# A Mamba and FP4 FFN layer on eight cores: rows of weights and tokens laid out in longer runs, weight work ahead of the turned x

## The chip, the cores and the metric

The kernel runs on the eight cores of one Trainium2 chip. Each core takes two of the sixteen sequences and repeats the weights; the cores don't talk to each other. The metric is the time of one execution on the device in microseconds (us), that of the slowest core.

## The reference

```python
xn = layernorm(x)                                  # x: (16, 256, 128)
xz = xn @ in_proj_w.T                              # 512 channels: x_in, z (256 each)
x_in = silu(causal_conv4(x_in) + conv_b)           # four taps per channel
dbc = x_in @ x_proj_w.T                            # 256 delta inputs, 16 B, 16 C
delta = softplus(dbc[..., :256] @ dt_proj_w.T + dt_proj_b)
h[t] = exp(delta * A) * h[t-1] + delta * B * x_in  # 16 states per channel, A = -exp(A_log)
y = (h * C).sum(states) + D * x_in
mamba = (y * silu(z)) @ out_proj_w.T
gate, up = fp4(xn) @ fp4(w_gate).T, fp4(xn) @ fp4(w_up).T   # 352 hidden
ffn = fp4(silu(gate) * up) @ fp4(w_down).T         # fp4: blocks of 16 along the last dimension
out = x + mamba + ffn
```

## The kernel before

A core holds its 512 tokens as four tiles of 128. Everything is 32-bit floating point. The engines run in parallel, each through its own list of instructions in order, and wait for each other on semaphores. TensorE is called PE in the profile, VectorE DVE, ScalarE ACT, GpSimd POOL and SyncE SP; SP and ACT also issue DMAs.

The work falls into a prologue and a scan.

The prologue loads x, the weights and the small vectors in their natural layout, and TensorE turns (transposes) them. `turn` is the helper that turns a row of blocks into one PSUM bank, and `product` multiplies with accumulation. LayerNorm runs on DVE with two steps on ACT (`ln_step` counts its steps); xn is turned into bank turn_ps[0], and ACT copies it into `xnT`, with three columns of padding ahead of each sequence. Channels 128 to 255 of x_in go through one product (misc_ps[1]) and four convolution steps on DVE (`conv_step`, lines 509 and 514). Channels 0 to 127 are convolved on TensorE: ACT scales in_proj's rows by each tap (`tap_nat`, line 356), TensorE turns these, ACT copies them (`convT`, line 364), and eight passes over shifted `xnT` add up the convolution (misc_ps[0]). An fp32 product is recorded as two passes. The delta projection is folded into one 256 by 256 matrix, dt_proj_w times the delta rows of x_proj_w (`delta_weights`, `deltaT`), in eight passes of 256 columns. Five small loads (`small_in`: the B and C rows of x_proj, three vectors, out_proj) are turned into dA_ps[1] and copied as `small_T`. `delta_in`, `conv_in` and `ffn_in` count the other loads; `conv_in` counts in_proj_w and the taps together. `WARM_UP` products of the identity (line 760) stand ahead of TensorE's first work.

ACT loads a function table (1.28 us each) ahead of each new function. After both halves of `x_in` it makes `dt` (softplus) and then copies `bc_rows`, the B and C rows over the tokens (line 386). SP stores these to DRAM, writes the C rows into a diagonal form in DRAM that a store of 1 MB of zeros has cleared (`c_diag`, line 280), and loads each B row back to all partitions (`b_rows`, line 284).

The FFN's weights and xn are quantised to FP4 in place by steps that DVE and POOL share: DVE takes the largest of each block (line 224), and three small steps make a scale; POOL multiplies by the reciprocal (line 225); DVE and POOL then round, and POOL multiplies by the scale. DVE does the weights' scale ahead of the convolution steps.

The scan runs in eight steps (two halves of the channels, four groups of four states). ACT makes the decay (line 330, `dA_ps`), POOL the input `dbx` from `u` and `b_rows` (line 687), DVE the scan of 512 tokens for each state (line 554, `hs`), TensorE turns the states and sums them with C (lines 717, 742), and the FFN's products lie between. At the end DVE multiplies the last group by C, adds, gates and adds the residual, TensorE projects (`out_mamba`, by token tiles), and SP stores the output in two halves.

The order on each engine is written out by hand; semaphores are the only thing that ties the engines.

## Time and profile before

| | |
|---|---|
| median of 3 runs | 94.48 us (94.43 to 94.72) |
| the profiled execution | 94.14 us |
| its span on the slowest core (core 6) | 92.3 us |
| spans of the eight cores | 90.0 to 92.3 us |
| PE, DVE, ACT, POOL busy on core 6 | 78%, 79%, 65%, 62% |
| DMA | 9.56 MB in 6258 packets, 4556 of them under 2 KB |

The profile is one execution. Its span runs from the first to the last instruction of a core; the time of the execution is 1.8 us longer. All starts below are in us from the start of the core's own span. A busy share is a mean over a prologue of some 24 us and a scan of some 68 us, which have different limits.

### The profile page before, as it was taken

The numbers are of one execution on the slowest core, as the hardware profiler recorded it, in microseconds if no ns is written. First come the engines' busy times: TensorE is split into PE (matmuls) and PEld (weight loads), VectorE is DVE, ScalarE is ACT, GpSimd is POOL, SyncE is SP. The second block draws the span as 40 slices with busy tenths as digits, with TensorE's granted clock in tenths as the row PEclk, the third lists the DMA queues.
The fourth block names the chain that finished last, engine by engine and source line by source line (L and its number), as shares of the span: only waits on it lengthen the run. The fifth ranks groups of instructions, "written<-read, shape, count | busy, mean of one in ns | idle before, by whom it ended". The sixth has DMA issues, their size and how long they took to land.

```text
span 92.3 us, 1503 instructions; the slowest of 8 cores (90.0 to 92.3 us)
## 1 busy us (share of the span) xinstructions
PE 71.9 (78%) x569; PEld 49.1 (53%) x569; DVE 73.3 (79%) x98; ACT 59.9 (65%) x105; POOL 57.5 (62%) x36
## 2 busy tenths in 40 slices
PE   3952999999599998987297089697595897998370
PEld 2220975532234534665285077586493896985260
DVE  0078274997978780499999999999999989999960
ACT  5012552979914999998755757687978999772000
POOL 6600017309799894992970879999589999930000
PEclk9999999999999999999759755799999999999999
DMA  1979910000018799868970000049000000000004
GB/s 36 274 183 248 408 75 0 0 0 0 0 28 232 236 176 344 209 181 277 312 300 32 0 7 0 0 105 346 11 0 0 0 0 0 7 0 0 0 0 114
DMA packets 6258, 9.56 MB, mean 104 GB/s; under 512 B 1510, under 2 KB 4556, under 8 KB 6124
## 3 DMA queue, kind: packets, MB, share of 16 engines
q1 hardware_dynamic: 5980, 9.22, 33.0%
q10 hardware_dynamic: 272, 0.26, 0.9%
q8 instruction: 4, 0.07, 0.3%
q14 instruction: 2, 0.02, 0.1%
HBM read 8.07 MB, written 1.41 MB: 103 GB/s over the span
## 4 chain that ended last, share of the span: by engine, by line
POOL 32%; DMA 17%; PE 14%; issue 13%; DVE 9%; ACT 5%; SPq 5%; POOLq 3%; DVEq 0%
POOL dbx L687 27%; DMA b_rows<-bc_rows_dram 8%; DMA conv_col<-in_L_attn_conv_w 8%; PE misc_ps L754 5%; DVE dbx L570 4%; DVE hs L554 4%; PE dA_ps L770 3%; POOL fp_quotients L235 3%; POOL fp_quotients L225 3%; POOLq L63 3%; PE misc_ps L877 2%; SPq L295 2%; DMA bc_rows_dram<-bc_rows 2%; PE y_ps L748 1%; ACT L380 1%
## 5 line engine op out<-in xcount | busy, mean ns | idle before, releaser
L687 POOL TENSOR_TENSOR dbx<-u,b_rows 128x1024 f32<-128x1024 f32 x14 | 34.9, 2522 | 3.9 <-DMA b_rows<-bc_rows_dram 3.3
L554 DVE TENSOR_TENSOR_SCAN hs<-dA_ps,dbx 128x512 f32<-128x512 f32 x32 | 37.0, 1203 | 0.5 <-ACT dA_ps L330 0.3
L717 PE MATMUL turn_ps<-ident,hs 128*128 128x128 f32 x112 | 18.5, 316 | 9.5 <-DVE hs L554 9.1
L330 ACT ACTIVATE dA_ps<-dt,A_col 128x510 f32<-128x510 f32 x32 | 21.7, 693 | 4.7 <-DVE hs L554 4.6
L717 PEld LDWEIGHTS turn_ps<-ident,hs 128*128 128x128 f32 x112 | 15.6, 200 | 12.4 <-DVE hs L554 10.5
L337 ACT COPY hT<-turn_ps 128x512 f32<-128x512 f32 x28 | 15.3, 588 | 3.5 <-PE turn_ps L717 3.4
L742 PE MATMUL y_ps<-hT,c_diag 128*32 128x128 f32 x224 | 8.9, 311 | 0.0
L225 POOL TENSOR_TENSOR fp_quotients<-fp_values,ffn_scale 128x1120 f32<-128x1120 f32 x1 | 2.1, 2096 | 9.8 <-DVE ffn_scale L223 9.8
L742 PEld LDWEIGHTS y_ps<-hT,c_diag 128*32 128x32 f32 x224 | 7.0, 148 | 1.4 <-issue 0.5
L760 PE MATMUL misc_ps<-ident 128*128 128x512 f32 x4 | 3.8, 1101 | 1.5 <-POOL ident L648 1.5
L463 DVE BATCH_NORM_STATS2 stats<-x_sb 128x6 f32<-128x128 f32 x4 | 0.9, 281 | 4.9 <-DMA x_sb<-in_L_attn_x 4.9
L225 POOL TENSOR_TENSOR fp_quotients<-fp_values,qh_scale 128x1408 f32<-128x1408 f32 x1 | 2.6, 2588 | 3.2 <-DVE qh_scale L223 3.2
L561 DVE TENSOR_TENSOR fp_values<-fp_values,misc_ps 128x352 f32<-128x352 f32 x3 | 1.6, 521 | 3.8 <-PE misc_ps L754 3.6
L570 DVE TENSOR_TENSOR dbx<-hs,b_rows 128x512 f32<-128x512 f32 x4 | 4.1, 1056 | 0.0
L754 PE MATMUL misc_ps<-xnT,inT 128*128 128x512 f32 x6 | 3.7, 704 | 0.0
L229 POOL TENSOR_TENSOR qx<-qx,qx_step 128x512 f32<-128x512 f32 x1 | 2.3, 2277 | 2.3 <-DVE qx_step L228 2.3
L754 PE MATMUL misc_ps<-xnT,convT 128*128 128x512 f32 x8 | 3.6, 592 | 0.0
L235 POOL TENSOR_TENSOR fp_quotients<-fp_quotients,qh_scale 128x1408 f32<-128x1408 f32 x1 | 2.6, 2593 | 1.6 <-DVE fp_quotients L233 1.6
L770 PE MATMUL dA_ps<-dtwT,xp_nat 128*128 128x256 f32 x8 | 3.4, 571 | 0.0
L872 PE MATMUL misc_ps<-downT,hqT 128*128 128x128 f32 (+1 forms) x24 | 3.0, 274 | 0.0
L342 ACT ACTIVATE rstd<-meanvar 128x4 f32<-128x4 f32 x1 | 0.2, 206 | 4.2 <-DVE meanvar L466 4.2
L224 DVE TENSOR_REDUCE ffn_scale<-fp_values 128x70 f32<-128x1120 f32 x1 | 1.3, 1319 | 2.0 <-DMA fp_values<-in_L_ffn_w_down 2.0
(148 smaller groups left out, 130.8 us busy)
## 6 DMA issues: line engine op xcount, KB each, us to landing
b_rows<-bc_rows_dram SPq DMA_DIRECT2D x10, 512.0 KB, 6.8
c_diag_dram<-c_diag SPq DMA_DIRECT2D x1, 1024.0 KB, 6.4
c_diag<-c_diag_dram SPq DMA_DIRECT2D x2, 512.0 KB, 10.0
x_sb<-in_L_attn_x SPq DMA_DIRECT2D x1, 256.0 KB, 4.1
dtw_nat<-in_L_attn_dt_proj_w ACTq DMA_DIRECT2D x1, 256.0 KB, 3.8
xp_nat<-in_L_attn_x_proj_w SPq DMA_DIRECT2D x1, 256.0 KB, 5.1
in_nat<-in_L_attn_in_proj_w SPq DMA_DIRECT2D x1, 256.0 KB, 5.2
out<-x_sb SPq DMA_DIRECT2D x2, 128.0 KB, 1.9
```

Of the source, the lines that this page charges most:

```text
L225: by_rcp = lambda eng, sc, src, q: eng.tensor_tensor(blk(q), blk(src), wide(sc, 2), ALU.mult)
L235: by_scale = lambda eng, sc, q: eng.tensor_tensor(blk(q), blk(q), wide(sc, 1), ALU.mult)
L330: act.activation(cols(dA_ps[j % 2][:, :]), cols(dt[:, half, :]), ACT.Exp, scale=A_col[:, half, s:s + 1]).then_inc(exp_done, 1)
L337: act.copy(hT[:, n % 2, 4 * q:4 * q + 4, :].rearrange("p o d -> p (o d)"), turn_ps[q % 2][:, :]).then_inc(hT_moved, 1)
L554: dve.tensor_tensor_scan(out=hs[n % 3][:, TOK * j:TOK * j + TOK], data0=dA_ps[j % 2][:, :], data1=dbx[n % 3][:, j, :], initial=0.0, op0=AL ...
L570: dve.tensor_tensor(prod[:, j, :], hs[(STEPS - 1) % 3][:, TOK * j:TOK * j + TOK], c_rows[:, j, :], ALU.mult).then_inc(multiplied, 1)
L687: pool.tensor_tensor(dbx[n % 3][:, 2 * p:2 * p + 2, :], u[:, half, :].unsqueeze(1).broadcast_to([P, 2, TOK]), b_rows[:, SG * sg + 2 * p:SG ...
L717: last = pe.transpose(turn_ps[q % 2][:, o * P:o * P + P], cols[:, 4 * q + o, :], ident[:, :])
L742: last = pe.matmul(y, lhsT=by_off(c_diag[:, sg, :])[:, off, :], rhs=hT[:, n % 2, off, :], start=False, stop=(n in (NSG - 1, STEPS - 2) and ...
L754: last = pe.matmul(ps, lhsT=l, rhs=r, start=(k == 0), stop=(k == len(lhs) - 1))
L760: pe.matmul(misc_ps[0][:, :], lhsT=ident[:, :], rhs=ident[:, :].unsqueeze(1).broadcast_to([P, TILES, P]), start=True, stop=True)
L770: return pe.matmul(dA_ps[0][:, DI * kb:DI * kb + DI], lhsT=xp_nat[:, c, kb * P:kb * P + P], rhs=dtwT[:, c, :], start=(c == 0), stop=(c == 1))
```

## The change

The token tiles take every fourth token (token 4p+t is row p of tile t) instead of 128 consecutive ones, and the 256 channels are split into even and odd ones (channel 2p+h is partition p of half h) instead of lower and upper. Loads that put two or four rows on a partition then read them as one run: x 2 KB instead of 512 B, x_proj and dt_proj 2 KB instead of 1 KB, in_proj 1 KB instead of 512 B, A_log 128 B instead of 64 B, the taps 32 B instead of 16 B. What reads these tiles steps over them in strides of 2 or 4: the turns, the copy of xnT, DVE's last additions and gates, and the weights of `out_mamba`. The natural order of tokens is kept in the convolution and in the scan.

Loads are shared anew: ACT issues eight (dt_proj, in_proj, the taps, the B and C rows, three vectors, A_log), SP issues x, x_proj, out_proj and the FFN's. `conv_in` and `delta_in` are split into `in_in`, `taps_in`, `xp_in` and `dtw_in`, each waited for where it is needed. TensorE does all delta weights and all small turns ahead of the turn of xn, then the taps' turn, then the products of x. ACT scales all four taps ahead of the copy of xnT and makes A behind the copy of convT. `WARM_UP` is 3 instead of 2.

```diff
--- before.py
+++ after.py
@@ -44,13 +44,13 @@
...
-WARM_UP = 2
+WARM_UP = 3
...
-    tiles_of = lambda ap: ap.rearrange("b l d -> (b l) d").rearrange("(t p) d -> p t d", p=P)
+    tiles_of = lambda ap: ap.rearrange("b l d -> (b l) d").rearrange("(p t) d -> p t d", p=P)
...
@@ -85,7 +85,7 @@
...
-        cols_nat = sb("cols_nat", [3 * HALVES, P])
+        cols_nat = sb("cols_nat", [3, DI])
...
@@ -94,7 +94,7 @@
...
-        convb_col, dtb_col, D_col = (channel_cols[:, HALVES * i:HALVES * i + HALVES] for i in range(3))
+        convb_col, dtb_col, D_col = (channel_cols.rearrange("p (c i) -> p i c", c=HALVES)[:, i, :] for i in range(3))
...
@@ -140,8 +140,10 @@
...
-        conv_in = sem("conv_in")
-        delta_in = sem("delta_in")
+        in_in = sem("in_in")
+        taps_in = sem("taps_in")
+        xp_in = sem("xp_in")
+        dtw_in = sem("dtw_in")
...
@@ -211,6 +213,23 @@
...
+        def halved(ap):
+            return ap.rearrange("p (m c) -> p c m", c=HALVES)
+        def tiled(ap):
+            return ap.rearrange("p (t b q) -> p b q t", t=TILES, b=SEQS)
+        def by_tile(ap):
+            return ap.rearrange("p b (q t) -> p b q t", t=TILES)
+        def of_tile(ap, t):
+            return ap.rearrange("p (q t) -> p t q", t=TILES)[:, t, :]
+        def of_pair(ap, b):
+            return ap.rearrange("p (q g t) -> p g q t", g=2, t=2)[:, b]
...
@@ -262,20 +281,14 @@
...
-            sp.dma_start(xp_nat[:, :, :], x_proj_w[0:DI, :].rearrange("(c p) k -> p c k", p=P)).then_inc(delta_in, 16)
-            sp.dma_start(in_nat[:, :, :], in_proj_w.rearrange("(c p) k -> p c k", p=P)).then_inc(conv_in, 16)
-            sp.dma_start(conv_col[:, :, :], conv_w.rearrange("(c p) o k -> p c (o k)", p=P)).then_inc(conv_in, 16)
+            sp.dma_start(xp_nat[:, :, :], x_proj_w[0:DI, :].rearrange("(p c) k -> p c k", c=2)).then_inc(xp_in, 16)
+            sp.dma_start(wo_nat[:, :], out_proj_w).then_inc(small_in, 16)
...
-            sp.dma_start(xp_bc_nat[:, :], x_proj_w[DI:DI + 2 * STATES, :]).then_inc(small_in, 16)
-            for i, src in enumerate((conv_b, dt_proj_b, D)):
-                sp.dma_start(cols_nat[HALVES * i:HALVES * i + HALVES, :], src.rearrange("(c p) -> c p", p=P)).then_inc(small_in, 16)
-            sp.dma_start(wo_nat[:, :], out_proj_w).then_inc(small_in, 16)
-            sp.dma_start(A_col[:, :, :], A_log.rearrange("(c p) s -> p c s", p=P)).then_inc(a_in, 16)
...
@@ -313,7 +326,14 @@
...
-            act.dma_start(dtw_nat[:, :, :], dt_proj_w.rearrange("(c p) k -> p c k", p=P)).then_inc(delta_in, 16)
+            act.dma_start(dtw_nat[:, :, :], dt_proj_w.rearrange("(p c) k -> p c k", c=2)).then_inc(dtw_in, 16)
+            act.dma_start(in_nat[:, :, :].rearrange("p (g h) k -> p g h k", g=2),
+                          in_proj_w.rearrange("(g p h) k -> p g h k", g=2, h=2)).then_inc(in_in, 16)
+            act.dma_start(conv_col[:, :, :], conv_w.rearrange("(p c) o k -> p c (o k)", c=2)).then_inc(taps_in, 16)
+            act.dma_start(xp_bc_nat[:, :], x_proj_w[DI:DI + 2 * STATES, :]).then_inc(small_in, 16)
+            for i, src in enumerate((conv_b, dt_proj_b, D)):
+                act.dma_start(cols_nat[i:i + 1, :], src.rearrange("(i d) -> i d", i=1)).then_inc(small_in, 16)
+            act.dma_start(A_col[:, :, :], A_log.rearrange("(p c) s -> p c s", c=2)).then_inc(a_in, 16)
...
@@ -347,21 +367,21 @@
...
-            act.wait_ge(conv_in, 32)
+            act.wait_ge(in_in, 16)
+            act.wait_ge(taps_in, 16)
...
-                if k == 2:
-                    act.wait_ge(made["xnT"], 1)
-                    act.wait_ge(pad_zeroed, 1)
-                    act.copy(xnT[:, :, PAD:PAD + SEQ], seqs(turn_ps[0][:, :])).then_inc(moved["xnT"], 1)
...
+            act.wait_ge(made["xnT"], 1)
+            act.wait_ge(pad_zeroed, 1)
+            act.copy(by_tile(xnT[:, :, PAD:PAD + SEQ]), tiled(turn_ps[0][:, :])).then_inc(moved["xnT"], 1)
+            act.wait_ge(turned_taps, 1)
+            act.copy(convT[:, :, :].rearrange("p k e -> p (k e)"), y_ps[0][:, :]).then_inc(moved_taps, 1)
...
-            act.wait_ge(turned_taps, 1)
-            act.copy(convT[:, :, :].rearrange("p k e -> p (k e)"), y_ps[0][:, :]).then_inc(moved_taps, 1)
...
@@ -504,6 +524,7 @@
...
+            dve.wait_ge(taps_in, 16)
...
@@ -626,15 +647,16 @@
...
-            seq = [slice(SEQ * b, SEQ * b + SEQ) for b in range(SEQS)]
...
-                dve.tensor_tensor(prod[:, 2, seq[b]], prod[:, 2, seq[b]], prod[:, 3, seq[b]], ALU.add).then_inc(multiplied, 1)
+                dve.tensor_tensor(of_pair(prod[:, 2, :], b), of_pair(prod[:, 2, :], b), of_pair(prod[:, 3, :], b), ALU.add
+                                  ).then_inc(multiplied, 1)
...
-                dve.tensor_tensor(yg[:, 1, seq[b]], y_ps[0][:, seq[b]], silu_z[:, 1, seq[b]], ALU.mult).then_inc(gated, 1)
+                dve.tensor_tensor(of_pair(yg[:, 1, :], b), of_pair(y_ps[0][:, :], b), of_pair(silu_z[:, 1, :], b), ALU.mult
+                                  ).then_inc(gated, 1)
...
@@ -760,40 +782,41 @@
...
-            pe.wait_ge(delta_in, 32)
-            turn(turn_ps[1], [dtw_nat[:, e, c * P:c * P + P] for c in range(2) for e in range(2)]).then_inc(turned_dtw, 1)
-            pe.wait_ge(conv_in, 32)
+            pe.wait_ge(dtw_in, 16)
+            turn(turn_ps[1], [halved(dtw_nat[:, e, :])[:, c, :] for c in range(2) for e in range(2)]).then_inc(turned_dtw, 1)
+            pe.wait_ge(in_in, 16)
...
-            def delta_weights(kb, c):
-                return pe.matmul(dA_ps[0][:, DI * kb:DI * kb + DI], lhsT=xp_nat[:, c, kb * P:kb * P + P], rhs=dtwT[:, c, :],
-                                 start=(c == 0), stop=(c == 1))
+            pe.wait_ge(xp_in, 16)
+            pe.wait_ge(moved_dtw, 1)
+            for kb in range(HALVES):
+                for c in range(2):
+                    last = pe.matmul(dA_ps[0][:, DI * kb:DI * kb + DI], lhsT=halved(xp_nat[:, c, :])[:, kb, :], rhs=dtwT[:, c, :],
+                                     start=(c == 0), stop=(c == 1))
+            last.then_inc(turned_delta, 1)
+            pe.wait_ge(small_in, 16 * 5)
+            for c in range(2):
+                pe.transpose(dA_ps[1][:, 32 * c:32 * c + 32], halved(xp_bc_nat[:, :])[:, c, :], ident[0:32, 0:32])
+            for c in range(2):
+                pe.transpose(dA_ps[1][:, 4 * STATES + 3 * c:4 * STATES + 3 * c + 3], halved(cols_nat[:, :])[:, c, :], ident[0:3, 0:3])
+            for d in range(HALVES):
+                at = 4 * STATES + 3 * HALVES + d * P
+                last = pe.transpose(dA_ps[1][:, at:at + P], halved(wo_nat[:, :])[:, d, :], ident[:, :])
+            last.then_inc(turned_small, 1)
...
-            pe.wait_ge(moved_dtw, 1)
-            for kb, c in ((0, 0), (0, 1), (1, 0)):
-                delta_weights(kb, c)
+            pe.wait_ge(taps_scaled, 1)
+            turn(y_ps[0], [tap_nat[:, k, :] for k in range(TAPS)]).then_inc(turned_taps, 1)
...
-            pe.wait_ge(taps_scaled, 1)
-            turn(y_ps[0], [tap_nat[:, k, :] for k in range(TAPS)]).then_inc(turned_taps, 1)
-            delta_weights(1, 1).then_inc(turned_delta, 1)
-            pe.wait_ge(small_in, 16 * 5)
-            for c in range(2):
-                pe.transpose(dA_ps[1][:, 32 * c:32 * c + 32], xp_bc_nat[:, c * P:c * P + P], ident[0:32, 0:32])
-            pe.transpose(dA_ps[1][:, 4 * STATES:4 * STATES + 3 * HALVES], cols_nat[:, :], ident[0:3 * HALVES, 0:3 * HALVES])
-            for d in range(HALVES):
-                at = 4 * STATES + 3 * HALVES + d * P
-                last = pe.transpose(dA_ps[1][:, at:at + P], wo_nat[:, d * P:d * P + P], ident[:, :])
-            last.then_inc(turned_small, 1)
...
@@ -874,7 +897,7 @@
...
-                    last = pe.matmul(out_bank(t), lhsT=lhs[:, tok[t]], rhs=w, start=False, stop=stop, skip_group_check=True)
+                    last = pe.matmul(out_bank(t), lhsT=of_tile(lhs, t), rhs=w, start=False, stop=stop, skip_group_check=True)
...
```

## Rows read from the trace of the kernel before

**Rows 1.** Spans and mean granted TensorE clock of three cores.
```profile
core 0: 92.2 us, clock 0.939
...
core 2: 90.0 us, clock 0.943
...
core 6: 92.3 us, clock 0.945
```

**Rows 2.** Chain that ended last, core 6: start us, us, what.
```profile
2.28 7.04 DMA conv_col<-in_L_attn_conv_w
...
11.12 2.56 PE dA_ps L770 x6
...
15.02 0.44 PE y_ps L748 x4
15.45 0.43 PE dA_ps L770 x2
...
16.53 3.45 PE misc_ps L754 x8
...
20.01 0.69 ACT x_in L379
...
24.01 0.58 ACT bc_rows L386
...
86.99 0.44 DVE dbx L634
```

**Rows 3.** Timeline of core 6, prologue: start, us, engine, line, operation [idle before].
```profile
0.77 0.48 ACTq L316 DMA_DIRECT2D dtw_nat<-in_L_attn_dt_proj_w  x1
...
1.53 3.78 PE L760 MATMUL misc_ps<-ident 128*128 128x512 f32 x4 [1.53 <-POOL ident L648]
...
7.25 1.12 DVE L480 TENSOR_SCALAR xn<-x_sb,meanvar,rstd 128x128 f32<-128x128 f32 x4
...
9.36 0.90 PE L748 MATMUL y_ps<-ident,in_nat 128*128 128x128 f32 x3 [1.83 <-DMA conv_col<-in_L_attn_conv_w]
...
11.05 1.32 DVE L224 TENSOR_REDUCE ffn_scale<-fp_values 128x70 f32<-128x1120 f32 x1 [1.96 <-DMA fp_values<-in_L_ffn_w_down]
...
13.47 1.54 PE L754 MATMUL misc_ps<-xnT,inT 128*128 128x512 f32 x2
...
15.49 0.58 ACT L364 COPY convT<-y_ps 128x512 f32<-128x512 f32 x1 [2.67 <-PE y_ps L748]
...
17.45 0.74 DVE L514 SCALAR_TENSOR_TENSOR conv_x<-misc_ps,conv_col,conv_x 128x506 f32<-128x506 f32 x1
...
18.19 0.70 ACT L373 ACTIVATE D_diag<-ident,small_T 128x128 f32<-128x128 f32 x2
```

**Rows 4.** Timeline of core 2, prologue.
```profile
8.59 1.46 PE L770 MATMUL dA_ps<-dtwT,xp_nat 128*128 128x256 f32 x6
9.82 1.32 DVE L224 TENSOR_REDUCE ffn_scale<-fp_values 128x70 f32<-128x1120 f32 x1 [0.73 <-DMA fp_values<-in_L_ffn_w_down]
...
12.32 2.10 POOL L225 TENSOR_TENSOR fp_quotients<-fp_values,ffn_scale 128x1120 f32<-128x1120 f32 x1 [8.53 <-DVE ffn_scale L223]
...
15.97 0.74 DVE L514 SCALAR_TENSOR_TENSOR conv_x<-misc_ps,conv_col,conv_x 128x506 f32<-128x506 f32 x1
...
21.61 0.57 ACT L386 COPY bc_rows<-y_ps 32x512 f32<-32x512 f32 x1
```

**Rows 5.** Timeline of core 6, the fourth scan step's first product on POOL.
```profile
43.20 4.68 POOL L687 TENSOR_TENSOR dbx<-u,b_rows 128x1024 f32<-128x1024 f32 x2 [1.82 <-DMA b_rows<-bc_rows_dram]
```

**Rows 6.** Timeline of core 0: the copy of bc_rows and the same product.
```profile
22.64 0.57 ACT L386 COPY bc_rows<-y_ps 32x512 f32<-32x512 f32 x1
...
42.73 4.73 POOL L687 TENSOR_TENSOR dbx<-u,b_rows 128x1024 f32<-128x1024 f32 x2 [4.02 <-DMA b_rows<-bc_rows_dram]
```

**Rows 7.** Groups by line and shape, core 6: strided operands (busy us, mean ns).
```profile
L717 PEld LDWEIGHTS turn_ps<-ident,hs 128*128 128x128 f32 x112 | 15.6, 200 | 12.4 <-DVE hs L554 10.5 <-issue 0.9 <-ACT hT L337 0.8
...
L577 DVE TENSOR_TENSOR yg<-y_ps,silu_z 128x512 f32<-128x512 f32 x1 | 1.0, 1018 | 0.0
```

## What the change will do, predicted from these rows

> **What bounds the kernel now.** I began with the spans and the mean clocks of all cores [rows 1]: the metric is the slowest core, core 6 at 92.3 us, and core 2 ends 2.3 us ahead of it with the same program. Then I read the chain that ended last on core 6 [rows 2]. It starts in the loads and runs through the prologue: the 4 KB load of the convolution taps lands 7.04 us after its issue and holds TensorE to 9.36; then come the turns of in_proj and x, six passes for the delta weights, the x product, the taps' turn, the last two delta passes, the small turns, and the eight passes of the convolution product from 16.53 to 19.98. From there ACT makes x_in's half 0 (20.01), and four steps later copies bc_rows (24.01). Every b_rows load comes out of that copy, and POOL's dbx products feed DVE's scans.
>
> Call the start of the bc_rows copy B. Core 6 ends 92.3 - 24.01 = 68.3 us after its B; core 2 ends 90.0 - 21.61 = 68.4 after its own [rows 1, 2, 4]. So a core's end moves with B, one for one, over a difference of 2.4 us. Core 0 is the exception: B is 22.64 and the end 92.2, 69.6 later, because its POOL sat 4.02 us before the product of 42.73, waiting for a b_rows load [rows 1, 6]; core 6 sat 1.82 there [rows 5]. The question is therefore what the change does to B, and which core's tail is then the longest.
>
> **TensorE's clock.** The granted-clock rows read 1.0 over the whole start, so I go by durations of equal shapes. On core 6 the six 256-column delta passes take 2.56 us, 0.427 each, and the last two 0.43 together, 0.215 each [rows 2]. That is a factor of two: the first six ran at the lower level (1.2 GHz), the last two at the upper (2.4 GHz). On core 2 all were at the upper level (six in 1.46) [rows 4]. What differed is what TensorE did before: on core 6 it stood idle 1.83 us ahead of the taps' landing at 9.36 [rows 3], and core 2 was in its delta passes at 8.59 already [rows 4]. Core 2 is thus a trial of this change's intention: clock up early, no late load in front of the x turn, B 2.4 us earlier.
>
> **The change, part by part** (core 6; starts and ends by its own span).
>
> Third warm-up product: two more 512-column passes at the price of the first four. These start at 1.53 and are busy for 3.78, so they end at 5.31; two more at about 0.86 give 7.03 [rows 3]. They cover idle time ahead of the first loaded weight. They cost nothing as long as something later sets the x turn, and they hold TensorE busy up to the weight work, which is why I take the upper level from about 7 on.
>
> Order on TensorE, at upper-level prices: dtw turn 0.44 (four turns [rows 2]) to 7.5; in turn, three quarters of it, 0.33, to 7.8; ACT moves dtwT (0.58 at the price of a 512-column copy [rows 3]) to about 8.15; eight delta passes at 0.215, 1.72, to 9.9; small turns 0.65 (15.88 to 16.53 lies between the delta and product rows of [rows 2]), two more instructions than before, so 0.7, to 10.6; x turn 0.44 to 11.05; taps' turn 0.44 to 11.5. xn is ready at 8.37 [rows 3], so the x turn is set by the weight work ahead of it, and the load of x in 2 KB runs is worth nothing by itself. The scaled taps need inT moved (8.7) and four ACT steps of 128 columns at 0.35 (two of them take 0.70 [rows 3]), 1.4 us, to 10.1: hidden, if the taps load lands by 8.7, as it should, issued near 1.7 with 7.04 to land [rows 2]. ACT moves xnT to 11.7; x product 0.9 to 12.6 (it ended at 15.0 before [rows 3]); ACT moves convT by 12.3; convolution product 3.45 to 16.05, against 19.98.
>
> ACT: after convT its work up to the end of D_diag is 16.07 to 18.89 before, 2.82 us [rows 3], and A's two steps (0.45) now stand behind convT: 12.3 + 0.45 + 2.82 = 15.6. No bound.
>
> DVE: let C be the end of its fourth convolution step. From the x product it takes 15.01 to 18.19, 3.18 [rows 3]: C = 15.8. But there is a second bound. DVE scales the FFN weights ahead of the convolution, and POOL's 2.10 us product follows; on core 2, where x was early, the convolution steps were stretched beside it: the load's release at 9.82 to C at 16.71 is 6.9 us [rows 4]. So C is at least the landing of w_down plus 6.9, and for 15.8 it must land by 8.9. It was 11.05 and 9.82 [rows 3, 4]. SP issues it in the eighth place instead of the ninth, 0.5 earlier at 0.48 an issue [rows 3]. Its fifteen issues become eight, with eight on ACT beside them, so all loads are issued by about 4.6 us instead of 8; half of what is loaded moves in runs of 2 KB instead of 512 B or 1 KB. I bound the landing by 8.3 (2.7 off core 6's, if the runs speed all loads) and 10.5 (only the 0.5 of the earlier issue off core 6's) and take 9.1: C = 16.0. From C to B core 2 takes 4.90 [rows 4]: B = 20.9. By core 6's own steps, half 1 of x_in after C (0.7), then half 0 at 16.7 and 4.00 to B [rows 2], it is 20.7; the convolution product, over at 16.05, is in time for that.
>
> The moved issues: eight on ACT's queue at 0.48 each [rows 3] end at 4.6, ahead of ACT's first own work, the two LayerNorm steps shortly before xn is begun at 7.25 [rows 3]; if the cover were gone it would be at most the 3.8 us of the eight issues. What is queued behind ACT's new wait for the taps is xnT's copy, and TensorE's x product waits for that. POOL's queue is not passed. On SP the 1 MB store of zeros moves up by seven issues, 3.4 us, to behind the FFN loads; it is in the way of ACT's small loads only if these are late (rival 3).
> The Trainium skill's page "DMA: Bandwidth & Descriptors", section "Issuing engines are not separate DMA queues", says that loads started from two engines interleave on the same 16 DMA engines and only the issue time is saved. By that rule alone the landing would be the 10.5 above, C 17.4 and B 22.3, a time of about 93.4, which is rival 1; no row of this trace parts the two.
>
> Strided access: weight loads with a stride of 16 elements take 200 ns [rows 7], so four-apart columns for the output products cost nothing that I can see. DVE's strided gate takes 1018 ns for 512 elements [rows 7], 0.5 per 256; the tail's pairs are 0.44 now on the chain [rows 2]. Bounds for the four tail steps: 0 and 4 x 0.07 = 0.3; I take 0.1. ACT's copy of xnT reads PSUM strided: 0 to 0.57 (twice its price); I take 0; the other end would move the x product, and B, by as much. The output store in 1 KB runs: 0 to -0.1.
>
> **The sum.** B = 20.9, so core 6 ends at 20.9 + 68.4 + 0.1 = 89.4. With core 0's tail it would be 90.6. All cores come to nearly the same B, so of eight tails between 68.3 and 69.6 the longest decides; before, the late cores had ordinary tails. I take 89.9 for the slowest: 2.4 off 92.3. The profiled execution took 94.14 (1.8 around its span), so 91.7; the median is 0.34 above it: 92.0, a gain of 2.5 us or 2.6%. Anything within 0.3% cannot be told from no change here.
>
> **Rivals.**
> 1. *FFN landing bounds the start.* w_down lands at 10 to 11 as now: C 16.9 to 17.9, B 21.8 to 22.8, time 92.9 to 93.9. For it: 6.9 us behind the landing is real on core 2. Against: fewer packets, earlier issue.
> 2. *All gain and no long tail:* w_down by 8.3, slowest tail 68.4: 89.1 span, 91.2.
> 3. *Slower: the small turns wait.* Five small loads now stand ahead of the x turn; the last of ACT's four is issued at about 3.65. With 7.04 us to land, as the taps had [rows 2], it is there at 10.7 where 9.9 is needed: 0.8 lost, still faster. The forecast's gain of 2.5 is gone when it lands after 12.4, 8.7 us after its issue, which it would have to spend behind the store of zeros; landing at 13.5 it costs 3.6, and the time is 95.6.
> 4. *The clock does not rise (the change does not do what it says).* All at the lower level: dtw turn to 7.9, in turn to 8.6, delta 3.4 to 12.0, small turns 1.1, x turn 0.9 to 14.0, x product from 14.8, convolution product to about 19.5: B 23.5, time 94.0 with core 6's ordinary tail and 94.6 with the forecast's. What TensorE does between 7.0 and 8.2 is turns alone, which speaks for it; core 2 came into its delta passes from turns alone too, and these ran at the upper level [rows 4], which speaks against it.
> The Trainium skill's page "TensorE: Matmul & The Clock Gate", section "Part 4: PE-mode transpose", says that transposes do not count as busy in the way matmuls do; by it this rival would hold.
>
> **Chances.** Forecast (91.4 to 92.7) 0.55; rival 1 0.18; rival 2 0.12; rival 4 0.10; rival 3 0.05. The range 90.9 to 93.9 holds the first three and leaves out rivals 3 and 4. Faster by over 0.3% (below 94.2): the first three and a little of rival 4, 0.87; same 0.06, from rival 4; slower 0.07, rival 3 and the rest of rival 4.
>
> **What would show it.** Delta passes (line of dA_ps<-dtwT,xp_nat) 0.215 us apart in all eight, as the last two are now; x turn starting near 10.6 on weight work, not on a load; the taps load no longer a releaser of TensorE; DVE's FFN scale step starting at 9.1; the x product done at 12.6; the bc_rows copy at 20.9 against 24.01; 68.3 to 69.6 from the copy to the end. Wrong would be: TensorE waiting for a small load ahead of the x turn; a DVE scale step after 10; the tail behind bc_rows growing on all cores because the quantising work on POOL, not B, then sets the first dbx.

## The result: 1.7% slower, and the profile after

| | before | after |
|---|---|---|
| median | 94.6 us (94.43 to 94.93, 4 runs) | 96.12 us (95.66 to 96.56, 4 runs) |
| ratio, 95% interval | | 1.0171 [1.0122, 1.0220] |
| profiled execution, its slowest span | 94.14, 92.3 (core 6) | 96.54, 94.8 (core 1) |
| start of DVE's FFN scale step, mean of 8 cores (the landing of w_down) | 10.62 | 10.94 |
| B, start of the bc_rows copy, mean and latest | 23.12, 24.15 | 23.04, 25.30 |
| last group's first addition to the end | 5.3 to 5.7 | 7.1 to 7.2 |
| DMA packets, those under 2 KB | 6258, 4556 | 4844, 2758 |

The forecast was 92.0 us. In the tables below "w_down" is the mean over the cores of that scale step's start, "B" the mean start of the bc_rows copy. The scale step starts 0.02 to 0.03 us behind the landing of w_down where DVE waits for it; on a few cores DVE still has work on xn and starts it up to 0.46 us behind the landing, so the means of the landings themselves are up to 0.11 us earlier. The prologue's means come from one execution of each kernel; the same prologue (the changed kernel, e1 and e0 below) gave 10.94, 10.54 and 10.41, so a difference of 0.5 us in one such mean says nothing alone. The profiled executions of e6, e8 and e10 were disturbed in the clock of some cores; the ratios leave such executions out, the medians hold all.

The spans of the changed kernel, for [rows 1]:

```profile
core 1: 94.8 us, clock 0.946
...
core 4: 92.3 us, clock 0.934
core 5: 94.4 us, clock 0.927
```

The chain that ended last, core 1 (start us, us, what), for [rows 2]:

```profile
4.08 7.93 DMA fp_values<-in_L_ffn_w_down
...
12.04 1.33 DVE ffn_scale L243
...
15.11 1.56 DVE qx_scale L240
...
18.23 0.70 DVE conv_x L535
18.93 0.02 issue
18.96 0.73 ACT x_in L396
19.69 0.14 issue
19.82 2.93 PE y_ps L827 x4
...
25.30 0.58 ACT bc_rows L406
...
87.68 0.44 DVE dbx L654
88.12 0.04 issue
88.16 4.01 PE misc_ps L900 x16
```

The chain begins in the load of w_down and not in the taps. It lands 7.93 us after its issue, DVE's convolution ends at 18.93, 6.89 after the scale step began, and the copy of bc_rows starts at 25.30. At the far end the sixteen output products take 4.01 us. Before, on core 6, they took 2.07, with weight loads of 191 ns (chain, then group):

```profile
87.47 2.07 PE misc_ps L877 x16
```

```profile
L877 PEld LDWEIGHTS misc_ps<-small_T,dbx 128*128 128x128 f32 x8 | 1.0, 191 | 1.6 <-DVE dbx L634 1.6
```

Last, the prologue's timeline on core 1, for [rows 3, 4]:

```profile
1.53 5.49 PE L782 MATMUL misc_ps<-ident 128*128 128x512 f32 x6 [1.53 <-POOL ident L670]
...
8.30 1.97 PE L795 MATMUL dA_ps<-dtwT,xp_nat 128*128 128x256 f32 x8 [0.26 <-ACT dtwT L367]
10.60 1.28 ACT L373 ACTIVATE tap_nat<-in_nat,conv_col 128x128 f32<-128x128 f32 x4 [2.04 <-DMA conv_col<-in_L_attn_conv_w]
...
10.88 0.42 PE L800 MATMUL dA_ps<-ident,xp_bc_nat 32*128 32x32 f32 x2 [0.61 <-DMA cols_nat<-in_L_attn_D]
...
11.79 0.60 PE L810 MATMUL turn_ps<-ident,xn 128*128 128x128 f32 x4
12.04 1.32 DVE L243 TENSOR_REDUCE ffn_scale<-fp_values 128x70 f32<-128x1120 f32 x1 [3.63 <-DMA fp_values<-in_L_ffn_w_down]
...
14.53 2.10 POOL L244 TENSOR_TENSOR fp_quotients<-fp_values,ffn_scale 128x1120 f32<-128x1120 f32 x1 [10.75 <-DVE ffn_scale L242]
...
15.02 1.64 DVE L240 TENSOR_SCALAR qx_scale<-qx_scale 128x32 f32<-128x32 f32 x1
...
19.82 2.93 PE L827 MATMUL y_ps<-x_in,deltaT 128*128 128x512 f32 x4 [2.20 <-ACT x_in L396]
```

TensorE does what was foreseen: the eight delta passes take 1.97 us, 0.246 each, the upper level. But it then waits for a small load, the x turn starts at 11.79, and DVE stands idle 3.63 us for w_down. A DVE step of 32 elements takes 1.64 us beside POOL's 2.10 us product (15.02). After a wait of 2.20 us the delta projection takes 2.93 us instead of 1.95 (e11, core 1). The view by stretches of core 1 (busy us of the engines, then granted clock, DMA share, GB/s) has this:

```profile
12.00:18.00 6.00, 5.39 (x18) 2.39 (x16) 5.86 (x9) 4.22 (x9) 2.10 (x1) 1.00 0.02 10
18.00:24.00 6.00, 4.17 (x6) 1.18 (x7) 5.25 (x11) 3.77 (x5) 3.36 (x3) 0.72 0.00 0
```

The granted clock is 1.00 from 12 to 18 us and 0.72 in the mean of the next 6: TensorE stood idle and was then partly at 1.2 GHz.

Core 5, the second slowest, is late for another reason:

```profile
8.93 0.90 PE L770 MATMUL y_ps<-ident,in_nat 128*128 128x128 f32 x3 [1.49 <-DMA in_nat<-in_L_attn_in_proj_w]
...
9.62 3.19 PE L795 MATMUL dA_ps<-dtwT,xp_nat 128*128 128x256 f32 x8
...
16.09 0.75 DVE L530 TENSOR_SCALAR conv_x<-misc_ps,conv_col 128x512 f32<-128x512 f32 x1 [2.46 <-PE misc_ps L776]
```

TensorE waited 1.49 us for in_proj, the granted clock from 8.9 to 11.2 us was 0.50, and the delta passes took 3.19 us instead of 1.90 to 1.97. The product of x ended at 16.06 and DVE waited 2.46 us for it, so there it, and not w_down, set the end of the convolution.

### The profile page after: what moved, and what is told of

It reads as the page before. It is cut to its first block, busy times and chain, and to the rows that moved or that the text cites. A ratio compares the mean times of both kernels' runs of the same rounds, so it can differ in the third digit from the quotient of the medians.

```text
span 94.8 us, 1512 instructions; the slowest of 8 cores (92.2 to 94.8 us)
## 1 busy us (share of the span) xinstructions
PE 74.9 (79%) x572; PEld 51.0 (54%) x572; DVE 74.1 (78%) x98; ACT 60.0 (63%) x105; POOL 57.5 (61%) x36
## 2 busy tenths in 40 slices
DMA packets 4844, 9.56 MB, mean 101 GB/s; under 512 B 1251, under 2 KB 2758, under 8 KB 4710
## 4 chain that ended last, share of the span: by engine, by line
POOL 31%; DMA 19%; DVE 16%; issue 11%; PE 10%; SPq 6%; POOLq 3%; ACT 1%; DVEq 0%
POOL dbx L709 26%; DMA b_rows<-bc_rows_dram 9%; DMA fp_values<-in_L_ffn_w_down 8%; DVE dbx L591 4%; PE misc_ps L900 4%; DVE hs L575 3%; PE y_ps L827 3%; POOL fp_quotients L254 3%; POOL fp_quotients L244 3%; PE y_ps L776 3%; POOLq L63 2%; DVE conv_x L535 2%; SPq L308 2%; DMA bc_rows_dram<-bc_rows 2%; DVE qx_scale L240 2%
## 5 line engine op out<-in xcount | busy, mean ns | idle before, releaser
L739 PE MATMUL turn_ps<-ident,hs 128*128 128x128 f32 x112 | 17.6, 304 | 9.3 <-DVE hs L575 8.8
L739 PEld LDWEIGHTS turn_ps<-ident,hs 128*128 128x128 f32 x112 | 14.8, 198 | 12.5 <-DVE hs L575 10.4
L782 PE MATMUL misc_ps<-ident 128*128 128x512 f32 x6 | 5.5, 1088 | 1.5 <-POOL ident L670 1.5
L827 PE MATMUL y_ps<-x_in,deltaT 128*128 128x512 f32 x4 | 2.9, 878 | 2.2 <-ACT x_in L396 2.2
L900 PE MATMUL misc_ps<-small_T,yg 128*128 128x128 f32 x16 | 4.2, 397 | 0.0
L900 PEld LDWEIGHTS misc_ps<-small_T,yg 128*128 128x128 f32 x16 | 4.0, 328 | 0.0
L782 PEld LDWEIGHTS misc_ps<-ident 128*128 128x128 f32 x6 | 1.9, 329 | 3.6 <-issue 2.1
```

The costliest lines, as they stand in the source:

```text
L739: last = pe.transpose(turn_ps[q % 2][:, o * P:o * P + P], cols[:, 4 * q + o, :], ident[:, :])
L782: pe.matmul(misc_ps[0][:, :], lhsT=ident[:, :], rhs=ident[:, :].unsqueeze(1).broadcast_to([P, TILES, P]), start=True, stop=True)
L827: last = pe.matmul(y_ps[1][:, :], lhsT=deltaT[:, k, 0:P], rhs=x_in[:, k, :], start=(i == 0), stop=(i == 1))
L900: last = pe.matmul(out_bank(t), lhsT=of_tile(lhs, t), rhs=w, start=False, stop=stop, skip_group_check=True)
```

## The experiments

Five questions, thirteen kernels. All are variants of the changed kernel; each is compared with the kernel before.

```
                      ratio   95% interval      median w_down   B    latest B  slowest span
changed kernel        1.0171 [1.0122, 1.0220]   96.12  10.94  23.04  25.30    94.8
e1_tile_major         1.0025 [0.9981, 1.0068]   94.65  10.54  22.32  22.70    92.0
e2_zeros_late         1.0175 [1.0102, 1.0249]   96.00  10.51  22.29  22.61    94.1
e3_both               0.9973 [0.9930, 1.0017]   94.18  10.63  22.41  22.95    92.2
e4_tokens_before      1.0142 [1.0088, 1.0195]   95.95  11.38  23.66  26.53    94.7
e5_order_only         1.0118 [1.0057, 1.0179]   95.98  11.69  23.95  25.91    94.3
e6_ffn_first          0.9986 [0.9939, 1.0034]   95.06   9.89  22.86  25.18    93.6
e7_warm_up_2          1.0138 [1.0082, 1.0195]   95.92  11.25  23.92  25.03    93.5
e8_layouts_only       0.9883 [0.9822, 0.9944]   93.88   9.76  22.70  23.47    92.8
e9_wo_behind          0.9931 [0.9896, 0.9967]   94.09  10.25  22.03  23.00    92.7
e10_ffn_first_runs    0.9899 [0.9839, 0.9960]   94.00   9.66  21.99  22.74    95.1
e11_all_behind        0.9870 [0.9831, 0.9909]   93.61   9.91  21.69  22.29    91.7
e12_small_behind      0.9910 [0.9884, 0.9936]   93.59  10.05  21.83  22.42    90.9
```

### Is it the stride of the output products' weights?

**e0_strides** adds groups of eight products and turns behind the last projection, over data already there, with the stride of one operand changed from group to group.

```diff
+            for i in range(8):
+                pe.matmul(y_ps[1][:, 0:P], lhsT=hs[0][:, 0:512].rearrange("p (q s) -> p s q", s=4)[:, 0, :],
+                          rhs=ident[:, :], start=True, stop=True)
```

> The changed kernel with 96 extra TensorE instructions behind the last projection, whose results are not used: eight products each with 128 weight columns read at a stride of 1, 2, 4, 8 and 16 elements from a scan tile, eight turns each at a stride of 1, 2, 4 and 16, and eight products each with the moving operand at 1, 4 and 16. Theory A (the stride of the weight columns is what made the last projections dear): weight loads of about 190 ns at stride 1 and 327 at stride 4, moving strides without effect. Rival B (a lower clock at the tail, or small_T's layout): all strides alike. Theory A does not say whether 8 and 16 are dearer still; the state turns at stride 16 take 198 ns, so 16 may be cheap.

Groups by line and shape, core 0, behind 90 us (busy us, mean ns): products whose weights have a stride of 16, 4, 2 and 1 (lines 974, 970, 968, 966), then turns with 4 and 1 (980, 976).

```profile
L970 PEld LDWEIGHTS y_ps<-ident,hs 128*128 128x128 f32 x16 | 3.8, 328 | 0.0
L974 PEld LDWEIGHTS y_ps<-ident,hs 128*128 128x128 f32 x16 | 3.6, 312 | 0.0
...
L968 PEld LDWEIGHTS y_ps<-ident,hs 128*128 128x128 f32 x16 | 2.0, 196 | 0.0
...
L966 PEld LDWEIGHTS y_ps<-ident,hs 128*128 128x128 f32 x14 | 1.6, 192 | 0.0
L980 PEld LDWEIGHTS y_ps<-ident,hs 128*128 128x128 f32 x8 | 1.1, 209 | 0.0
...
L976 PEld LDWEIGHTS y_ps<-ident,hs 128*128 128x128 f32 x8 | 1.0, 155 | 0.0
```

A product's weight load takes 192 ns packed, 196 at a stride of 2 and 328 at a stride of 4; a turn's takes 155 packed, 208 at 2 and 209 at 4. The 200 ns of [rows 7], from which the prediction read that a stride is free, belong to a turn. There the stride had its price in it already, and a product pays another one.

**e1_tile_major** writes the gates and the last sum tile by tile, so that DVE takes the stride and TensorE's weights are packed.

```diff
-                dve.tensor_tensor(of_pair(yg[:, 1, :], b), of_pair(y_ps[0][:, :], b), of_pair(silu_z[:, 1, :], b), ALU.mult
+                dve.tensor_tensor(tile_major(yg[:, 1, :], b), of_pair(y_ps[0][:, :], b), of_pair(silu_z[:, 1, :], b), ALU.mult
-                    last = pe.matmul(out_bank(t), lhsT=of_tile(lhs, t), ...
+                    last = pe.matmul(out_bank(t), lhsT=lhs[:, tok[t]], ...
```

> The changed kernel with the gated outputs and the last sum written tile by tile by VectorE, so that the output projections read contiguous weight columns. The long runs of the loads stay. Theory A: the stretch from the last sum to the end falls from 7.1 to about 5.4 us, the time by 1.7 us from 96.1 to about 94.4. Rival B: no change. The strided writes on VectorE may cost up to 0.5 us.

The tail of core 1, first of the changed kernel, then of e1 (start us, us):

```profile
88.16 1.94 PEld L900 LDWEIGHTS misc_ps<-small_T,dbx 128*128 128x128 f32 x8 [1.13 <-DVE dbx L654]
...
90.00 1.96 PEld L900 LDWEIGHTS misc_ps<-small_T,yg 128*128 128x128 f32 x8
```

```profile
86.58 1.07 DVE L660 TENSOR_TENSOR u<-dbx 128x256 f32<-128x256 f32 x2
87.25 0.98 PEld L906 LDWEIGHTS misc_ps<-small_T,u 128*128 128x128 f32 x8 [1.80 <-DVE u L660]
...
88.16 0.98 PEld L906 LDWEIGHTS misc_ps<-small_T,yg 128*128 128x128 f32 x8
```

Eight loads take 0.98 us instead of 1.94, and from the last group's first addition to the end it is 5.4 us on all cores instead of 7.1 to 7.2. DVE pays 0.3 for the pair of strided sums (1.07 against 0.76 with packed writes). The ratio falls from 1.0171 to 1.0025: the stride is the whole loss against before, and without it the change still gains nothing. That is the second question.

### Is the store of zeros in the way of the FFN's loads?

**e2_zeros_late** makes SP wait for the FFN loads ahead of the 1 MB store; **e3_both** has this and the tail of e1.

```diff
             sp.wait_ge(c_sb_zeroed, 1)
+            sp.wait_ge(ffn_in, 16 * 5)
             sp.dma_start(c_dram, c_diag[:, :, :]).then_inc(c_zeroed, 16)
```

> The changed kernel with the 1 MB store of zeros held back until the FFN weights have landed. Theory C (the store, issued 3.4 us earlier than before the change, shares the DMA engines with the FFN weights and delays them): VectorE's FFN scale step starts about 1.5 us earlier, near 9.4 instead of 10.9 in the mean of the cores, and the copy of bc_rows with it, down to 21.3; time 94.6. Rival D (the loads alone fill the engines until then): the scale step moves by less than 0.3 us, time unchanged.

> Both edits together. If A and C hold and are independent: 96.1 - 1.7 - 1.5 = 92.9. With D in place of C: 94.4.

The store lands in 4.0 us instead of 7.4 to 9.9, and w_down at 10.51 and 10.63, as in e1 (10.54) without it. The ratios, 1.0175 and 0.9973, don't differ from those of the kernels without the wait. The loads are late by themselves.

### What do the runs bring, and what the order?

**e4_tokens_before** takes back the token tiles alone, **e5_order_only** both layouts. **e8_layouts_only** has both layouts (with e1's tail), and the issues, waits, order and WARM_UP of before.

```diff
 e4 against the changed kernel
-    ... rearrange("b l d -> (b l) d").rearrange("(p t) d -> p t d", p=P)
+    ... rearrange("b l d -> (b l) d").rearrange("(t p) d -> p t d", p=P)
 e5 against e4 (so too in_proj, dt_proj, the taps and A_log)
-            sp.dma_start(xp_nat[:, :, :], x_proj_w[0:DI, :].rearrange("(p c) k -> p c k", c=2))
+            sp.dma_start(xp_nat[:, :, :], x_proj_w[0:DI, :].rearrange("(c p) k -> p c k", c=2))
```

> The changed kernel with the token tiles of before (128 consecutive tokens in a tile, x loaded and the output stored in runs of 512 bytes), so that no tail step and no output product is strided; channels, order and shared issues stay as changed. Theory S (the stride of the output products' weights is the tail's loss, and a DVE detour only moved part of it): from the last group's first addition to the end 5.4 us as before, bc_rows to the end 68.1 to 69.6, B at 22.0 to 22.9, slowest core 91.0 to 91.8, median about 93.6, ratio 0.985 to 0.995. Rival R (the 2 KB runs of x were what the landing of the loads owes to the change): w_down's landing at 11.3 or later and B at 23 or more, median 94.4 or more.

> The kernel before with TensorE's and ACT's new order, the split waits, the shared issues and WARM_UP 3, and no new layout at all: the loads keep their runs of 512 bytes and 1 KB. Theory T (the loads fill the DMA engines, at 235 to 240 GB/s whatever the run: their share reads 0.9 to 1.0 from 3 to 11 us in both kernels, so w_down's landing is set by the bytes ahead of it): w_down lands at 10.4 to 10.9 in the mean as with the long runs, B and the median within 0.3% of e4_tokens_before. Rival R (the run length counts): landing at 11.3 or later, B 0.5 us or more later than in e4_tokens_before, median 0.5% or more above it.

> The kernel before (its issues, its order on TensorE and ACT, WARM_UP 2) with both new layouts and with the tail written tile by tile as in e1_tile_major. It completes a square with the landing of w_down as the measure, in the mean of the cores: 10.62 us with the order of before and short runs, 11.69 with the new order and short runs (e5_order_only), 10.54 with the new order and long runs (e1_tile_major). Theory A (the two act apart: the long runs give 1.1 us, the new order, which puts out_proj, the B and C rows, the vectors and A_log beside or ahead of the FFN's loads, takes 1.1): w_down lands near 9.5; the x turn still stands behind the taps load, so B is 22.0 to 23.0 and the median 0 to 1% below the kernel before. Rival M (the runs help only where the new order has made the queues full): landing at 10.3 to 10.7, median the same or slower.

```
start of the FFN scale step, mean     short runs             long runs
order and issues of before            10.62 (before, 1)      9.76 (e8, 0.9883)
new order and issues                  11.69 (e5, 1.0118)    10.54 (e1, 1.0025)
```

I expected e4 and e5 at about 93.6 us and both came to 96. Theory S holds for what it was about: in e4 the tail is 5.3 us and four of eight cores end 68.4 to 68.5 after their B. But the 2 KB runs of x were needed for the landing, as its rival R had it: w_down came to 11.38, B to 23.66, the median to 95.95. Of the 94.7 us of e4's slowest core the clock has a part as well: its TensorE waited 3.25 us for in_proj, the delta passes took 3.62 and B was 26.53. Theory T, that the run length doesn't matter to the landing since the engines are full anyway, falls by the landing of 11.69, though e5's median is that of e4.

From 3 to 9 us the DMA share is 0.91 to 0.96 in the mean of the cores, and the rate 237 GB/s in the kernel before and 239 in e5, against 248 in the changed kernel, 250 in e1 and 262 in e8. That full engines move more in long runs is not shown by this: e2 and e3 have the long runs too, and moved 237 and 234 in this stretch, where they have no store of zeros, with w_down no later than in e1.

Long runs bring w_down 0.9 (old order) and 1.15 us (new order) forward; the new issues put it back by 1.07 and 0.8. In the ratios the two cancel as well: 0.9883 times 1.0118 is 1.0000, and with both the ratio is 1.0025. What the layouts give at the landing, the order takes. What the order gives is a B nearer to the landing. In the kernel before and in e8, B is 5.0 to 6.2 us behind C on seven of eight cores, since the convolution product there ends at 17.7 to 20.1, and from the scale step to B it is 12.50 and 12.94 in the mean; in e1 it is 11.78.

The second thing that short runs do is seen at SP on core 6 of e5:

```profile
2.84 0.70 SPq L290 DMA_DIRECT2D fp_values<-in_L_ffn_w_gate  x1
3.59 2.00 SPq L288 DMA_DIRECT2D fp_values<-in_L_ffn_w_up  x1
...
6.26 0.62 SPq L291 DMA_DIRECT2D fp_values<-in_L_ffn_w_down  x1
```

One issue takes 2.00 us where 0.46 is usual, and w_down's issue, planned for 4.1, is at 6.26. The longest issue is 1.0 to 3.0 us on the cores of e5, 0.5 to 1.3 in the kernel before, which has the same short runs, 0.5 to 1.0 in the changed kernel and 0.46 to 0.73 in e8. With long runs and the new issues one core of e9 has 1.43. What makes an issue long is not shown.

### Does the landing set B, and what in the order holds it up?

**e6_ffn_first** is e4 with SP's FFN loads right behind x, the taps first on ACT's queue, and delta weights and small turns behind the product of x. **e10_ffn_first_runs** is this on e1, with in_proj first on ACT's queue, the zeros late and WARM_UP 4. **e9_wo_behind** is e1 with out_proj's load behind the FFN's and the small turns behind the product of x; **e12_small_behind** moves ACT's last five (the B and C rows, the three vectors and A_log) there too; **e11_all_behind** has all of SP's old issue order under e9's order on the engines.

```diff
 e9 against e1 (the small turns move on TensorE as well)
-            sp.dma_start(wo_nat[:, :], out_proj_w).then_inc(small_in, 16)
             for m, w in enumerate((w_gate, w_up)):
             ...
             sp.dma_start(ffn_nat[:, 6 * P:WQ], w_down).then_inc(ffn_in, 16)
+            sp.dma_start(wo_nat[:, :], out_proj_w).then_inc(small_in, 16)
 e12 against e9
+            sp.dma_start(xp_bc_nat[:, :], ...)     (so too the three vectors and A_log; ACT's issues of them go)
```

> e4_tokens_before with the FFN's five loads issued by SP right behind x and ahead of x_proj and out_proj, the taps first on ACT's queue, and the delta weights and small turns moved on TensorE behind the product of x. Theory T: 0.4 MB less stands ahead of w_down at about 240 GB/s, so it lands 1.5 us or more earlier, near 9.0; C is its landing plus 6.9, about 15.9, B 20.8 to 21.3, slowest core 89.5 to 91.0, median 91.5 to 92.8. Rival Q (below some B the end no longer follows it, because b_rows loads and POOL set it): B as above but bc_rows to the end 69.6 or more on most cores, median 93 or more. Rival R: w_down still lands after 10 and B stays at 22.

> e1_tile_major with the 128 KB load of out_proj issued by SP behind the FFN's five loads and the small turns moved on TensorE behind the product of x. Theory T (bytes ahead of w_down at about 240 GB/s): it lands 0.5 us earlier than in e1_tile_major, near 10.0, C near 16.9, B near 21.8 and the median 0.3 to 0.8% below e1_tile_major, whose ratio to before was 1.0025. Rival: the landing stays at 10.4 or more, the loads of ACT's queue take the room.

> The order of e6_ffn_first (FFN loads behind x, delta weights and small turns behind the product of x), with x in 2 KB runs and the tail tile by tile as in e1_tile_major, in_proj first and the taps second on ACT's queue, the store of zeros behind the FFN loads, and WARM_UP 4. In e6_ffn_first three cores kept the upper clock and had B at 21.2 to 21.3 and ends at 89.6 to 89.8; the others lost it in a wait for in_proj (7.70) and had the convolution product done at 19.3 to 21.1 instead of 16.6. Theory: in_proj lands by 7 and the fourth warm-up reaches to it, so all cores keep the clock: w_down near 9.4, B 21.0 to 21.6, slowest core 90.0 to 91.0 (0.7 us of strided writes included), median 92.0 to 93.2. Rival Q (the clock falls anyway in a wait of TensorE between the turns): delta passes and the convolution product at the lower level on several cores, B over 23 there, median 94 or more.

> The engine order of e9_wo_behind (weight work ahead of the turned x, small turns behind the product of x, WARM_UP 3, long runs, tail tile by tile) with the issue order of the kernel before: SP issues all but dt_proj, and the small loads, out_proj and A_log stand behind w_down. e8_layouts_only had w_down at 9.76 us in the mean with these issues, but the x turn behind the taps load and the lower clock, so that B was 22.8. Theory I (the issues set the landing, the engine order the rest): w_down at 9.6 to 9.9, C its landing plus 6.9, B its landing plus 11.8, 21.5 in the mean and 22.0 on the latest core, which ends at 90.5 to 91; the median is 1.2 to 2.0% below before. Rival Z (the earlier starts of the weight work depend on ACT's issues: in_proj and the taps now come later on SP): the product of x is over after 13.5, C and B follow it, B 22.3 or more, the median no better than e8_layouts_only, 1.2% below before.

> e9_wo_behind with ACT issuing only dt_proj, in_proj and the taps; the B and C rows, the three vectors and A_log (51 KB, most of it in runs of 128 bytes to 1 KB) are issued by SP behind the FFN's loads. e9_wo_behind had w_down at 10.25 us in the mean, e8_layouts_only at 9.76. Theory S (what goes ahead of w_down counts, small loads too): 9.7 to 10.0, B 21.5 to 21.8. Rival Q (the second queue as such costs it, since its loads share the engines with the FFN's from the first microsecond): 10.2 or more, no change of the median against e9_wo_behind, 0.7% below before.

On all cores of e1, e9, e11 and e12 C is 6.88 or 6.89 us behind the scale step's start and B 4.89 or 4.90 behind C. Core 2 of e11:

```profile
10.06 1.32 DVE L246 TENSOR_REDUCE ffn_scale<-fp_values 128x70 f32<-128x1120 f32 x1 [1.85 <-DMA fp_values<-in_L_ffn_w_down]
...
16.21 0.74 DVE L538 SCALAR_TENSOR_TENSOR conv_x<-misc_ps,conv_col,conv_x 128x506 f32<-128x506 f32 x1
...
21.85 0.57 ACT L409 COPY bc_rows<-y_ps 32x512 f32<-32x512 f32 x1
```

So in these kernels the landing sets B. In e11 and e12 it has little left to give: on cores 1 and 3 of e11 and 1 and 4 of e12 the load had landed 0.24 to 0.46 us before DVE was through with xn. Out_proj behind the FFN loads brings the landing from 10.54 to 10.25 and the ratio from 1.0025 to 0.9931, which is more than these 0.3 us account for; with the small loads behind as well it is 10.05 and 0.9910, with all issues as before 9.91 and 0.9870. The steps go the way of "what is ahead of w_down counts", but each is less than 0.5 us, the intervals of e9, e12 and e11 overlap, and the share of each part stays open. e11 fits its theory nearly (w_down 9.91 for 9.6 to 9.9, B 21.69 for 21.5, latest 22.29 for 22.0, ratio inside the 1.2 to 2.0%); rival Z falls, since the product of x is over at 12.35 in the mean. e11 has the lowest ratio of the study; e8, e10 and e12 can't be told from it.

e6's median missed its range by over two us: w_down came to 9.89 and not 9.0, and four cores lost the clock. Cores 0 and 1 of e6:

```profile
7.70 0.84 PE L770 MATMUL y_ps<-ident,in_nat 128*128 128x128 f32 x3 [1.92 <-DMA in_nat<-in_L_attn_in_proj_w]
...
12.04 1.91 PE L776 MATMUL misc_ps<-xnT,inT 128*128 128x512 f32 x2
```

```profile
5.95 0.49 PE L770 MATMUL y_ps<-ident,in_nat 128*128 128x128 f32 x3
...
9.15 1.02 PE L776 MATMUL misc_ps<-xnT,inT 128*128 128x512 f32 x2
```

Core 0 stood idle 1.92 us for in_proj right behind the warm-up, and its product of x took 1.91 us, 1.2 GHz; core 1 went straight on and took 1.02, 2.4 GHz. B was 24.57 on the one and 21.28 on the other. In e10, with in_proj first and a fourth warm-up, all cores had the delta passes in 1.97 to 2.00 us and B at 21.4 to 22.7; its ratio is 0.9899, short of the forecast.

### Does the third warm-up raise the clock, and is that worth time?

**e7_warm_up_2** is e4 with WARM_UP 2.

> e4_tokens_before with WARM_UP 2. Theory W (the third warm-up is what holds the clock at its upper level for the delta passes; TensorE then idles between 5.3 and 7): the six first delta passes take 0.427 us each on most cores, the x turn starts some 1.5 us later, but DVE's FFN scale bounds C, so B moves by 0 to 0.6 us and the median is 0 to 0.6% above e4_tokens_before. Rival V (the clock rises without it): delta passes 0.215 each on most cores, median the same within 0.3%.

Core 6 of e7, then core 2 of e4:

```profile
1.53 3.78 PE L782 MATMUL misc_ps<-ident 128*128 128x512 f32 x4 [1.53 <-POOL ident L670]
...
10.07 3.62 PE L795 MATMUL dA_ps<-dtwT,xp_nat 128*128 128x256 f32 x8
```

```profile
1.53 5.13 PE L782 MATMUL misc_ps<-ident 128*128 128x512 f32 x6 [1.53 <-POOL ident L670]
...
8.34 1.90 PE L795 MATMUL dA_ps<-dtwT,xp_nat 128*128 128x256 f32 x8
```

Without the third warm-up the eight passes take 2.8 to 3.6 us on all cores; with it 1.90 to 1.97 on seven of eight (3.62 on core 5). Theory W holds, and yet the ratios are 1.0138 and 1.0142: no difference that can be told. Most of the up to 1.7 us lies ahead of the x turn while DVE waits for w_down. Not all of it: in e7 C is 3.17 to 3.20 behind the end of the x product on all eight cores, so the product sets it there, and C is 19.03 in the mean against 18.57.

## Why the prediction was wrong

On the slowest core the prediction's sum was 9.1 + 6.9 + 4.9 + 69.0 = 89.9. Measured on core 1: 12.04 + 6.89 + 6.37 + 69.5 = 94.8.

1. **w_down's landing at 9.1: wrong, the largest miss**, 2.9 us on core 1 and 1.8 in the mean of the scale step's start (10.94). On five of eight cores it was outside even the bounds of 8.3 to 10.5. I added two gains, the earlier issue and the longer runs, and left out what the new issue order puts ahead of or beside the load: out_proj's 128 KB, the small loads and A_log, some 180 KB that stood behind it before. The four kernels above price both: runs -0.9 to -1.15, order +0.8 to +1.07. The earlier issue was worth nothing; the load took 7.93 us to land on core 1 instead of the 6.2 of core 6 before. Rival 1 had the mechanism, no gain at the landing, and 10.5 for its size. The Trainium skill's page "DMA: Bandwidth & Descriptors", section "Issuing engines are not separate DMA queues", says that loads of two engines interleave on the same DMA engines. The trace agrees: w_down's issue starts at 4.36 in the mean of the cores instead of 5.20, and its scale step at 10.94 instead of 10.62.
2. **Four-apart weight columns at nothing: wrong**, some 1.7 us on every core (last group's first addition to the end 7.1 to 7.2 for 5.3 to 5.7), 1.5% by the ratios of the changed kernel and e1. The step failed because the row that priced it, 200 ns at a stride of 16, was a turn's, and the row to put beside it, 191 ns for a packed load of the output products, was not looked for; nor were two bounds for this price kept, as was done for DVE's steps. The Trainium skill's page "SBUF — State Buffer", section "Door 1: The DMA port swizzle (why `[64,N]` ≈ `[32,N]`)", says that SBUF has lines of 16 bytes, that at least two hits in a line are needed for full bandwidth, and that fp32 can be strided by 4 for free. A product's weights agree with the two hits, 196 ns at a stride of 2 and 328 at 4. The free stride of 4 the measurement contradicts, and a turn pays at 2 already (208 ns against 155).
3. **C = landing + 6.9 and B = C + 4.90: right** on seven of eight cores each, and on all cores of e1, e9, e11 and e12, though read from one core that was early [rows 4]. They hold only as long as TensorE is ahead: the x product sets C on core 5 and in e7, the convolution product or the clock sets B in e6, e8 and e10.
4. **The clock: right in the delta passes on seven cores**, wrong on core 5, where they took 3.19 us behind a wait of 1.49 us for in_proj: C came 8.01 behind the scale step instead of 6.89. It was wrong too in a place that had no term: on core 1 TensorE waited 2.20 us for x_in and came back at the lower level, 1.48 us on B. Not all of this reached the end, since POOL's FFN work follows C and not B: its first dbx product starts 6.25 behind B on core 1 and 7.56 on core 6. Rival 4 fell on seven cores: dtw's and in_proj's turns stood between the warm-up and the delta passes, and these were at the upper level. The rule cited for that rival, from the Trainium skill's page "TensorE: Matmul & The Clock Gate", section "Part 4: PE-mode transpose", did not decide on these seven.
5. **The x turn at 10.6, the product of x over at 12.6:** 11.8 and 14.2 on core 1, 14.2 in the mean. The taps landed 8.8 us after their issue, at 10.5 where 8.7 was assumed, and the small loads at 10.9 where 9.9 was needed: rival 3's mechanism, with 1.0 us of its 3.6. It cost nothing on seven cores: on core 1, 14.2 + 3.18 = 17.4 is less than C. On core 5 it set C: 16.06 + 3.18 = 19.24.
6. **The tail, 68.3 to 69.6 behind B:** 69.5 to 71.3, the old lengths plus the 1.7. On core 1 it is 69.5, since part of the late B was hidden (62.4 from B to the last group's first addition; 62.7 to 63.9 before).
7. **Strided access of DVE and ACT at nothing to 0.3: right** (pairs 0.76 and 0.75 as before, xnT's copy 0.59 for 0.58).

With the stride mended (e1) nothing is gained, and e11, which mends the landing too, is 1.3% faster, half of what was foreseen. The landing mended alone was not run; an estimate from e11's 93.6 and the 1.7 us is 95.3, slower than before. What keeps e11 from the forecast is its landing at 9.9 instead of 9.1 and the longest stretch behind B, 70.1 us on core 0.

One thing stays open in e1 and e11: they lose part of what B gains. In e1 B is 0.8 us earlier in the mean and 1.45 on the latest core, yet the slowest span is 0.3 shorter. From B to the last group's first addition it is 63.08 in the mean before, 63.48 in e1 and 63.61 in e11; from there to the end 5.4 in all three, so the strided sums and gates of the tail are not it. The strided gate ahead of it takes DVE 1.2 us instead of 1.0. In e11, where all cores come to B within 0.9 us, the four cores whose POOL waited 3.0 to 3.5 us for b_rows took 63.6 to 64.8, the four that waited 1.5 to 2.6 took 63.1 to 63.2, with the same strided writes. That speaks for the b_rows loads; no run parts the two.

## What to carry to other kernels

Read the price of a strided operand from a pair of rows, packed and strided, of the same kind of instruction; a strided row alone says nothing. When a transfer's landing decides, count the bytes and descriptors that stand ahead of it on all queues: moving any load forward moves that one back, and giving a second queue work is not an earlier landing. And before crediting a longer run, an earlier issue or a warmer clock, ask what the next thing waits for; here the warmer clock and the earlier weight work ended for the most part in DVE's wait for one load.

## What the hardware showed that I had not expected

- TensorE's moving operand pays for a stride as well, where e0's expectation had none. Core 7 of e0, products with packed weights and a moving operand of stride 1 and 4 (busy us, mean ns):

```profile
L986 PE MATMUL y_ps<-hs,ident 128*128 128x128 f32 x16 | 3.8, 404 | 0.0
...
L984 PE MATMUL y_ps<-hs,ident 128*128 128x128 f32 x16 | 1.9, 275 | 0.0
```

- Longer runs brought a load 0.9 to 1.15 us forward though the DMA share read 0.91 to 0.96 either way. A stretch's rate does not tell it: 237 and 239 GB/s from 3 to 9 us with short runs, 234 to 262 with long ones.
- One issue on SP took 2.00 us on core 6 of e5 and up to 3.0 on another core, 0.46 being usual.
- A wait of TensorE of 1.49 us (core 5) or 2.20 (core 1) was followed by work at the lower clock.
- A DVE step of 32 elements took 1.64 us beside a POOL product of 2.10 (15.02 and 14.53 on core 1), 1.39 on core 1 of e11, and 0.17 on core 5, where that product was over; the 6.9 us from the landing to C have this in them.
